# Attention in a fused macaron layer: who makes the fp16 halves of q, k and the turned results

**Profiler page.** The page is one execution under the profiler, slowest core; times in us unless marked ns, Lnnn a source line. Parts: engine busy times, 40 slices in busy tenths (PEclk is TensorE's granted clock), DMA queues, the critical chain, the costliest instruction groups (busy, mean ns, idle before and its releaser), DMA issues.

```text
span 3452.6 us, 76458 instructions
## 1 busy us (share of the span) xinstructions
PE 3223.7 (93%) x28848; PEld 2677.1 (78%) x28848; DVE 2967.2 (86%) x5704; ACT 2367.8 (69%) x4315; POOL 845.1 (24%) x910
## 2 busy tenths in 40 slices
PE   4999996999999999999999999999999999799998
PEld 4999994677777777777777777777777777699998
DVE  8999984888888888888888888888888888899996
ACT  3666653777777777777777777777777777466664
POOL 2344321222222122222122222122222122233331
PEclk8999998999999999999999999999999999899999
DMA  3133312222323233222233223223222323111110
GB/s 108 60 98 89 103 39 66 61 56 67 91 51 70 62 80 71 63 75 67 54 78 79 57 65 85 58 56 99 59 55 63 78 62 117 34 54 56 56 55 31
DMA packets 160348, 235.74 MB, mean 68 GB/s; under 512 B 30064, under 2 KB 71152, under 8 KB 159728
## 3 DMA queue, kind: packets, MB, share of 16 engines
q1 hardware_dynamic: 159984, 230.84, 25.4%
HBM read 95.49 MB, written 34.61 MB: 38 GB/s over the span
## 4 chain that ended last, share of the span: by engine, by line
PE 42%; DVE 17%; issue 16%; ACT 7%; POOL 2%; DVEq 0%; ACTq 0%; POOLq 0%
DVE at_e_rows L1550 8%; PE ffn_gu_ps L505 7%; PE at_side_ps L1295 7%; PE at_t_ps L1377 6%; PE at_o_ps L1393 5%; DVE at_eT_lo L1556 4%; ACT at_eT_hi L1466 4%; PE ffn_down_ps L530 4%; PE at_s_ps L1366 3%; PE at_s_ps L1367 3%; PE at_side_ps L1344 3%; PE at_side_ps L1307 1%; DVE at_v_masked L1528 1%; PE ffn_hT_ps L475 1%; DVE at_oT_lo L1514 1%
## 5 line engine op out<-in xcount | busy, mean ns | idle before, releaser
L1556 DVE SCALAR_TENSOR_TENSOR at_eT_lo<-at_t_ps,at_eT_hi 128x512 f16<-128x512 f32 (+3 forms) x1536 | 852.4, 555 | 268.6 <-ACT at_eT_hi L1466 246.7
L1458 ACT ACTIVATE at_e_rows<-at_e_rows,at_neg_max 128x1024 f32<-128x1024 f32 (+7 forms) x1024 | 791.5, 773 | 321.3 <-DVE at_neg_max L1550 319.3
L1466 ACT ACTIVATE at_eT_hi<-at_t_ps 128x512 f16<-128x512 f32 (+3 forms) x1536 | 742.8, 484 | 158.3 <-PE at_t_ps L1377 144.7
L1550 DVE CUSTOM_DVE_ANT_0 at_e_rows<-at_s_ps,at_strip,keep_s_scale 128x1024 f32<-128x1024 f32 (+7 forms) x1024 | 827.7, 808 | 7.0 <-PE at_s_ps L1367 6.2
L1377 PE MATMUL at_t_ps<-at_ident,at_e_rows 128*128 128x128 f32 x4608 | 802.5, 285 | 1.8
L1393 PE MATMUL at_o_ps<-at_v_cols,at_eT_hi 128*128 128x132 f16 x4608 | 611.3, 222 | 10.1 <-ACT at_o_raw L1477 6.4
L1393 PE MATMUL at_o_ps<-at_v_cols,at_eT_lo 128*128 128x66 f16 x4608 | 568.6, 193 | 0.0
L1366 PE MATMUL at_s_ps<-at_kh_st,at_q_st 128*128 128x512 f16 (+3 forms) x1536 | 502.2, 327 | 18.3 <-DVE at_acc L1540 12.5
L1377 PEld LDWEIGHTS at_t_ps<-at_ident,at_e_rows 128*128 128x128 f32 x4608 | 493.8, 141 | 7.1 <-ACT at_e_rows L1458 6.5
L1393 PEld LDWEIGHTS at_o_ps<-at_v_cols,at_eT_hi 128*128 128x128 f16 x4608 | 433.6, 97 | 79.2 <-DVE at_eT_lo L1556 15.7
L1367 PE MATMUL at_s_ps<-at_kl_st,at_q_st 128*128 128x512 f16 (+3 forms) x1536 | 481.9, 327 | 0.0
(11 more groups left out here) (219 smaller groups left out, 6576.9 us busy)
## 6 DMA issues: line engine op xcount, KB each, us to landing
at_kh_st<-at_k_hi SPq DMA_DIRECT2D x256, 128.0 KB, 2.3
at_kl_st<-at_k_lo SPq DMA_DIRECT2D x256, 128.0 KB, 2.4
at_w_qk<-w_qk_split SPq DMA_DIRECT2D x65, 256.0 KB, 3.0
at_q_st<-at_q_hi SPq DMA_DIRECT2D x128, 128.0 KB, 2.4
at_q_st<-at_q_lo SPq DMA_DIRECT2D x128, 128.0 KB, 2.4
at_w_v<-w_v_split SPq DMA_DIRECT2D x66, 128.0 KB, 2.4
ffn_x_rows<-in_L_attn_query_dram SPq DMA_DIRECT2D x32, 256.0 KB, 3.2
ffn_x_res<-in_L_attn_query_dram SPq DMA_DIRECT2D x32, 256.0 KB, 3.7
```

What stands on the lines that cost most here:

```text
L1458: nc.scalar.activation(e_rows[:, n % 4, :w], e_rows[:, n % 4, :w], ACT.Exp, bias=neg_max[:, n % 4:n % 4 + 1], scale=-1.0).then_inc(sem("ex ...
L1466: nc.scalar.activation(eT[0][:, i % EBUF, :count * P], t_ps[i % TBUF][:, :count * P], ACT.Copy, scale=PSCALE).then_inc(sem("eT_hi"), 1)
L1550: nc.vector.tensor_tensor_reduce(e_rows[:, n % 4, :w], s_ps[n % 2][:, col:col + w], strip[:, SEQ - w:], keep["s_scale"][:, 0:1], BIGGEST, ...
L1556: nc.vector.scalar_tensor_tensor(out=eT[1][:, i % EBUF, :count * P], in0=t_ps[i % TBUF][:, :count * P], scalar=PSCALE, in1=eT[0][:, i % EB ...
```

**Old kernel.**

| | before |
|---|---|
| median of three runs | 3453.69 us |
| profiled execution, its own time | 3454.41 us |
| its span in the profile | 3452.6 us |
| busy in the span: TensorE, VectorE, ScalarE, GpSimd | 93%, 86%, 69%, 24% |
| attention, 430 to 3060 us, busy: TensorE, VectorE, ScalarE, GpSimd | 2464.44, 2222.27, 1890.36, 578.37 us of 2630 |
| stretch of 1700 to 2300 us, busy: the same | 572.97, 515.85, 451.19, 130.77 us of 600 |
| one low half on VectorE (128x512, out of side_ps), k, q, o_turn | 0.691, 0.691, 0.682 us |
| granted TensorE clock, 430 to 3060 us | 0.99 |

**Computes.**

```python
q, k, v = (split_heads(x @ W) for W in (Wq, Wk, Wv))
w = einsum('bhqd,bhkd->bhqk', q, k) / 64 + causal
w = softmax(w) * clip((arange(s) + span_val * s) / 33, 0, 1)
w = w / (w.sum(-1, keepdims=True) + 1e-8)
out = einsum('bhqk,bhkd->bhqd', w, v)
x = x + out.reshape(b, s, 1024) @ Wo
```

**Patch.** For q, k and o_turn inside the pairs, ScalarE now copies the bank as 32-bit words into new SBUF buffers (side_raw) and that copy frees the bank. GpSimd then makes the high half by a copy to fp16 and the low half by a subtraction, both out of SBUF. VectorE no longer makes these six low halves of a pair. The start, the turned input, v and wo stay as they were.

```diff
+        side_raw = {n: sb(f"raw_{n}", [P, 2, CHUNK]) for n in ("q", "k", "o_turn")}
 # gpsimd
+            def split(kind, c, g, gp, par_p):
+                if kind == "o_turn":
+                    hi, lo = (oT[s][:, par_p, c * GROUP:(c + 1) * GROUP].rearrange("p j n -> p (j n)") for s in range(2))
+                    names, count = ("oT_hi", "oT_lo"), 2 * gp + (c + 1)
+                    pool.wait_ge(sem("wo_added"), 2 * gp - (2 if par_p else 0) + AHEAD["wo_added"])
+                    pool.wait_ge(sem("o_turn_raw"), 2 * gp + (c + 1))
+                else:
+                    hi, lo = (side[kind][s][:, c * CHUNK:(c + 1) * CHUNK] for s in range(2))
+                    names, count = (f"{kind}_hi", f"{kind}_lo"), 2 * g + (c + 1)
+                    pool.wait_ge(sem(f"{kind}_raw"), 2 * g - 2 + (c + 1))
+                nc.gpsimd.tensor_copy(hi, side_raw[kind][:, c]).then_inc(sem(names[0]), 1)
+                pool.wait_ge(sem(names[0]), count)
+                nc.gpsimd.tensor_tensor(lo, side_raw[kind][:, c], hi, ALU.subtract).then_inc(sem(names[1]), 1)
...
                 if before:
                     sums(g - 1)
+                if after:
+                    for kind, c in (("q", 0), ("q", 1), ("k", 0)):
+                        split(kind, c, g + 1, None, None)
+                if before:
                     outputs(g - 1)
+                if after:
+                    split("k", 1, g + 1, None, None)
+                if before:
+                    for c in range(2):
+                        split("o_turn", c, None, g - 1, 1 - par)
                 if after:
                     values(g + 1, 0 if fresh else r + 1, 1 - par)
 # tensor, piece(..., raw=True) inside the pairs
+                    if raw:
+                        return f"{kind}_raw", 2 * g - 2 + (c + 1)
                     return f"{kind}_lo", 2 * g + (c + 1)
...
+                    if raw:
+                        return "o_turn_raw", 2 * gp + (c + 1)
 # scalar
+            def keep_raw(kind, c, g, gp):
+                if kind == "o_turn":
+                    act.wait_ge(sem("oT_lo"), 2 * gp - 2 + (c + 1) + AHEAD["oT_lo"])
+                    copy_side(side_raw[kind][:, c], "o_turned", 2 * gp + (c + 1), "o_turn_raw")
+                else:
+                    act.wait_ge(sem(f"{kind}_lo"), 2 * g - 2 + (c + 1))
+                    copy_side(side_raw[kind][:, c], f"{kind}_done", 2 * g + (c + 1), f"{kind}_raw", (-1.0 if kind == "q" else 1.0) / XSCALE)
...
-                    elif kind.endswith("_hi"):
-                        piece(kind[:-3], i, g + 1, g - 1, 1 - par)
+                    elif kind in ("q_hi", "k_hi", "o_turn_hi"):
+                        keep_raw(kind[:-3], i, g + 1, g - 1)
 # vector
-                    elif kind.endswith("_lo"):
+                    elif kind in ("v_lo", "wo_lo"):
```

More of the change, by code:

```diff
@@ L686 @@
 AHEAD = {"exp_done": 2, "max_done": 2, "eT_lo": TBUF, "value_done": NG + 1, "o_copied": OBUF, "wo_added": 5, "v_cols": 2, "turned": NG,
-         "o_sum": 1}
+         "o_sum": 1, "oT_lo": 2}
 PA_ORDER = (0, 1, 2, 3)
@@ L1280, in _ @@
             pool.sem_inc(sem("o_sum"), AHEAD["o_sum"])
+            pool.sem_inc(sem("oT_lo"), AHEAD["oT_lo"])
             over_pairs(pool, start, pair)
@@ L1309, in project_values, with piece @@
                 last.then_inc(sem("v_done"), 1)
-            def piece(kind, c, g, gp, par, par_p, prev, bank=side_ps):
+            def piece(kind, c, g, gp, par, par_p, prev, bank=side_ps, raw=False):
                 side_free(prev)
@@ L1336, in piece @@
                     last.then_inc(sem("o_turned"), 1)
-                    return "oT_lo", 2 * gp + (c + 1)
+                    if raw:
+                        return "o_turn_raw", 2 * gp + (c + 1)
+                    return "oT_lo", 2 * gp + (c + 1 + AHEAD["oT_lo"])
                 if c == 0:
-                    pe.wait_ge(sem("oT_lo"), 2 * gp + 2)
+                    pe.wait_ge(sem("oT_lo"), 2 * gp + (2 + AHEAD["oT_lo"]))
                     pe.wait_ge(sem("w_out"), gp * 8 + 8)
@@ L1421, in pair @@
                     elif kind in PIECES:
-                        prev = piece(kind, i, g + 1, g - 1, 1 - par, 1 - par, prev)
+                        prev = piece(kind, i, g + 1, g - 1, 1 - par, 1 - par, prev, raw=True)
             g = BATCH * PAIRS - 1
-            free = [("oT_lo", 2 * g), ("eT_lo", g * NG + (NG + AHEAD["eT_lo"])), ("o_copied", g * NO + (NO + AHEAD["o_copied"]))]
+            free = [("oT_lo", 2 * g + AHEAD["oT_lo"]), ("eT_lo", g * NG + (NG + AHEAD["eT_lo"])), ("o_copied", g * NO + (NO + AHEAD["o_copied"]))]
             def outputs(*pieces):
```

**Outcome.** The edit saved 2.1% of the run time.

The kernel after takes 3378.63 us (median of four runs, 3376.77 to 3379.51) where the kernel before takes 3453.31 us in the same call: a ratio of 0.9786, 95% interval 0.9772 to 0.98. That is 74.7 us less. The span of the profiled execution fell from 3452.6 to 3376.6 us.

What follows compares the result with a forecast made beforehand. The prediction took TensorE to bound the attention, busy 573 of the 600 us between 1700 and 2300 us. From 3454 us it subtracted 58 us for the bank's release and 7 us for VectorE's load: 3389 us, range 3362 to 3436 us.

Steps and rivals of the forecast that it cites:

- the earlier release of the side bank: TensorE's waits for low halves of o_turn and q should go: 0.9 us a pair, 58 us over 64 pairs.
- VectorE's lighter load: VectorE loses six operations, 4.1 us a pair; its v and wo readers leave the bank sooner: 7 us, an estimate.
- 27 us of idleness as nearly all waits for the side bank: TensorE, 1700 to 2300 us: busy 573 of 600 us, the rest nearly all side-bank waits, 14.6 us for o_turn and q.
- these halves come before their readers: GpSimd's halves of k and o_turn were to come later than in the kernel before, yet before their readers.
- GpSimd's pieces cost what v's cost: GpSimd's two operations a piece were to take 0.62 and 1.17 us, 11 us a pair on top of 8.
- Three of them fit in front of o_norm: Three GpSimd pieces, 5.4 us, fill a 7.0 us wait, so o_norm starts about when it did; slack thin.
- VectorE did not slow down beside GpSimd: Little contention expected, as VectorE's low halves hardly varied (0.68 to 0.69 us); slowing was part of the slower case, about 3524 us.

**Why the prediction was right in the total and wrong in its split.**

The time was forecast at 3389 us (3362 to 3436) and came out at 3378.6 us, against 3453.3 us before. The direction, the place and the range held.

**Main cause.** Six operations of 0.69 us a pair left VectorE, out of a pair of 36.7 us, and this pays in two ways of about the same size: VectorE's other work comes sooner, and TensorE no longer finds the side bank held until such an operation ends. With the halves still made by GpSimd, a kernel in which VectorE does six operations of that length a pair for nothing, and holds the side bank until they end, takes 3462.9 us. With the same operations but ScalarE's copy freeing the bank (the load put back alone) it takes 3424.4 us, and without the operations, which is the kernel after, 3378.6 us. With the operations cut to 0.16 us, and the bank still held until they end, it takes 3383.3 us: the length of these operations carries both effects, 79.6 us together.

**What failed: the split of the sum.** The prediction put 58 us on the earlier release of the side bank and 7 us on VectorE's lighter load. Measured in that order, the earlier release with the load in place is worth 38.5 us (3462.9 to 3424.4 us), and taking the load away after it 45.8 us (3424.4 to 3378.6 us). The load was undersized more than sixfold, the release oversized by half; that the total was met is luck. The two do not simply add in any order: once the operations are short, the release itself is worth only 4.7 us (3383.3 to 3378.6 us), because what delayed it was mostly the operation's own length.

**Why the load was undersized.** The sum counted only TensorE's idle time in which it waited for the side bank (57.6 us in the whole kernel before: 47.9 for o_turn, 9.7 for q), and for the rest of VectorE's work only its readers of that bank, v and wo. TensorE's waits for these two come to 12.1 us with the load put back alone and to 9.2 us in the kernel after: 3 us of the 45.8. The list of the stretch from 1700 to 2300 us, out of which the prediction read 27 us of idleness as nearly all waits for the side bank, gives these waits 21.7 us. The row maxima and the low halves of the exp-scores stand in the same queue, and the exponentials waited 319.3 us for the maxima in the kernel before, 214.5 us after, and 339.9 us again with the load put back alone. That wait sat on ScalarE, and the sum did not use it. That the load works through the maxima and these low halves is read from the waits; no run changed one of them by itself. TensorE's own idle time shows only part of the effect: from the kernel after to the one with the load put back, its span less its busy time rises by 15 us (179.9 to 195.2 us) while the time rises by 46 us. The modelled busy time took the rest (3196.7 to 3228.8 us), for the same number of matmuls and with lengths of single ones within 1 ns (285 and 284 ns for those that turn the exp-scores); where these 32 us sit stays open.

**Why the release was oversized.** The waits that vanished were 57.6 us (63.2 us when the late release is put back beside the load), but the release was worth 38.5 us. Part is given back. With the load in place and the bank freed early, TensorE waits 22.5 us, in 31 pairs, before the output projection, and 13.5 us for VectorE's low halves of the exp-scores; with the bank held late these are 5.0 and 3.2 us. The first of the two is a wait for GpSimd: in one pair of the kernel after, read in the timeline, it finishes the low half of o_turn 0.1 us before the output projection starts. In the kernel after it is 22.6 us. The prediction said that these halves come before their readers; for this reader they come too late.

**What held.** GpSimd's pieces cost what v's cost, 0.61 and 1.16 us, as in the prediction (0.62 and 1.17 us). Three of them fit in front of o_norm: its wait for rden fell from 435.6 to 30.2 us over the whole kernel, and TensorE waited for o_norm twice for 11.0 us, before and after alike. VectorE did not slow down beside GpSimd: its low halves of the exp-scores take 555 ns in the mean before and after. The reason given for this was only that lengths did not vary before; what the runs showed is that it hangs on the operands. VectorE's heavy operations in the attention (row maxima, low halves) have one of their two tensors in PSUM. With six operations a pair put back on VectorE that read two SBUF tensors the kernel took 3557.9 us, with six of nearly the same length that read one it took 3424.4 us.

**What cancelled.** What is left of the change costs something: with VectorE's load and the late release both restored, while GpSimd makes the halves and ScalarE writes 32-bit words, the kernel takes 3462.9 us, ratio 1.0026 to the kernel before, about 9 us. The prediction had no term for it. The measured sum is 38.5 + 45.8 - 9 = 75 us; the forecast was 58 + 7 = 65 us. The release was put 20 us too high and the load 39 us too low, and 9 us were left out: these errors mostly cancelled.

**What to carry to other kernels.**

When an operation leaves a busy in-order engine, count what its other products gain, and not only the wait that names the operation: look at who waits for that engine anywhere, on engines off the critical path too. Before moving work to GpSimd, look at VectorE's operands: with at most one tensor in SBUF the two ran side by side, with two in SBUF they took turns. A filler that stands in for removed work must read as many SBUF tensors as that work did, and not only last as long.

**What the runs showed of the hardware.**

A scalar_tensor_tensor of VectorE with both tensors in SBUF waited for a running GpSimd operation and, at 512 elements, made GpSimd wait in turn. With 512 elements it lasted 0.67 to 2.20 us, with a single column 0.14 to 1.67 us; GpSimd's 128x512 copies of q and k went from 0.61 to 1.07 us in the median beside the 512-element ones, and stayed at 0.61 us beside the single column. Row statistics over one SBUF tensor of 512 elements, in the same place, stayed within 682 and 698 ns. The kernel after has what looks like a small case of it: the 16-element denominator, computed from two SBUF operands, took 180 to 190 ns before and up to 455 ns after (median 182 and 208 ns). The profile counts the blocked time as busy, so a wait of this kind appears in no list of waits; it shows only in the spread between the shortest and the longest of equal instructions.
